# Where the late updates of the residual stream are made in a two-layer attention kernel

## What was changed

The updates of the 26 pairs 6 to 31 leave VectorE, their statistics stay. GpSimd makes each in two instructions, a multiplication of `ff` by `gain` in place and an addition to `X`. They stand in two places of its iteration: ahead of the rope sums, and between the first split of the maxima and the split of the keys. In iteration 0 these are 2 and 2 pairs, in iteration 1 they are 3 and 3, in iterations 2 to 9 one and one. VectorE keeps the statistics, each behind a wait for its pair's addition, at head steps moved to fit. GpSimd's program is written out up to iteration 11 in place of a loop from iteration 3 on.

```diff
--- before.py
+++ after.py
@@ -210,6 +210,7 @@
         f_tanh = sem("f_tanh")
         f_step = sem("f_step")
         f_upd = sem("f_upd")
+        late_upd = sem("late_upd")
         g_xn = sem("g_xn")
         g_xT = sem("g_xT")
         g_xTs = sem("g_xTs")
@@ -1048,6 +1049,11 @@
             e.wait_ge(f_upd, n + 1)
             vector_stats(e, n, ff_vec)
 
+        def late_stats(e, n):
+
+            e.wait_ge(late_upd, 2 * (n - FIRST_CHUNK) + 2)
+            vector_stats(e, n, ff_vec)
+
         def gain_norm(e, chunk, first, end):
 
             c = slice(first, end)
@@ -1083,14 +1089,16 @@
                 gain_norm(e, 1, FIRST_CHUNK, PAIRS)
             if n == -1 and h == 6:
                 gain_clip(e, 1, FIRST_CHUNK, PAIRS)
-            if n in (0, 1) and h % 3 == 1 and h < 15:
-                ff0_update(e, FIRST_CHUNK + 5 * n + h // 3)
+            if n == 0 and h in (5, 6, 14, 15):
+                late_stats(e, FIRST_CHUNK + (5, 6, 14, 15).index(h))
+            if n == 1 and h in (1, 5, 6, 13, 14, 15):
+                late_stats(e, FIRST_CHUNK + 4 + (1, 5, 6, 13, 14, 15).index(h))
             if n == 1 and h == 15:
                 vector_var(e, FIRST_CHUNK, SECOND_CHUNK, ff_vec, SECOND_CHUNK + NORM_STEPS)
             if n == 2 and h == 1:
                 vector_rstd(e, 6, FIRST_CHUNK, SECOND_CHUNK)
-            if 2 <= n < 10 and h in (3, 11):
-                ff0_update(e, SECOND_CHUNK + 2 * (n - 2) + h // 8)
+            if 2 <= n < 10 and h in (6, 14):
+                late_stats(e, SECOND_CHUNK + 2 * (n - 2) + h // 8)
             if n == 9 and h == 15:
                 vector_var(e, SECOND_CHUNK, PAIRS, ff_vec, PAIRS + 2 * NORM_STEPS)
             if n == 10 and h == 1:
@@ -1379,6 +1387,28 @@
                 nc.gpsimd.tensor_tensor(gated, relu_out, side[:, pair[1], :],
                                         ALU.mult).then_inc(s["gated"], 1)
 
+            def late_update(n):
+
+                e.wait_ge(f_step, 8 * 2)
+                nc.gpsimd.tensor_scalar(ff[:, n, :], ff[:, n, :], gain[:, n:n + 1], None,
+                                        ALU.mult).then_inc(late_upd, 1)
+                wait_apart(e, (late_upd, 2 * (n - FIRST_CHUNK) + 1))
+                nc.gpsimd.tensor_tensor(X[:, n, :], X[:, n, :], ff[:, n, :], ALU.add).then_inc(late_upd, 1)
+
+            def late_updates(r, part):
+
+                n = num(r) if isinstance(r[0], int) else -1
+                if n == 0:
+                    steps = ((0, 1), (2, 3))[part]
+                elif n == 1:
+                    steps = ((4, 5, 6), (7, 8, 9))[part]
+                elif 2 <= n < 10:
+                    steps = (10 + 2 * (n - 2) + part,)
+                else:
+                    steps = ()
+                for step in steps:
+                    late_update(FIRST_CHUNK + step)
+
             def iteration(r):
                 p1, p3, m1 = at(r, 1), at(r, AHEAD), at(r, -1)
                 if l == 0:
@@ -1392,14 +1422,16 @@
                     if r[1] == 2 and not isinstance(r[0], int):
                         add_unpacked(r[0])
                 else:
+                    late_updates(r, 0)
                     rot_sum("A", "q", p3, 0, q_rest)
                     rot_sum("B", "k", p3, 1, k_rest)
                     split("q", p3, Qp, q_rest, "q_mid", "q_parts")
                     split_max(e, nc.gpsimd, s, l, p1, 0)
+                    late_updates(r, 1)
                     split("k", p3, Kp, k_rest, "k_mid", "k_parts")
                     split_max(e, nc.gpsimd, s, l, p1, 1)
 
-            iterations(e, iteration, extra and (lambda n: extra(e, n)), last=(l == 0))
+            iterations(e, iteration, extra and (lambda n: extra(e, n)), last=(l == 0), loop_from=(1, 4)[l])
 
         def pool_prepare(e, n):
```

## What the kernel has to compute

```python
x = x + L0_xattn(layernorm(x), ctx, ..., 64)   # banded attention, 8 heads
x = x + L0_ffn(layernorm(x), weight, scale)    # the updates meant here
x = x + L1_xattn(layernorm(x), ctx, ...)       # full attention with rope
x = x + L1_ffn(layernorm(x), ...)

def L0_ffn(x, weight, scale):
    out = einsum('bln,nk->blk', x, weight) * scale
    v_norm = maximum(norm(out, axis=-1, keepdims=True), EPS)
    out = out * (tanh(v_norm) / (v_norm + EPS))
    o_norm = maximum(norm(out, axis=-1, keepdims=True), EPS)
    return out * minimum(0.99 / o_norm, 1.0)
```

## Where the time went without the edit

| | |
|---|---|
| time, median of 3 (lowest to highest) | 1335.5 us (1334.51 to 1337.08) |
| profiled execution, its own time | 1332.8 us |
| its span in the profile | 1331.0 us |
| TensorE matmul busy | 1259.3 us, 95% |
| VectorE (DVE) busy | 906.8 us, 68% |
| ScalarE (ACT) busy | 848.2 us, 64% |
| GpSimd (POOL) busy | 676.3 us, 51% |
| mean granted TensorE clock | 0.984 of full speed |

### One profiled run, no edit

The page is one execution under the profiler, slowest core; times in us unless marked ns, Lnnn a source line. Parts: engine busy times, 40 slices in busy tenths (PEclk is TensorE's granted clock), DMA queues, the critical chain, the costliest instruction groups (busy, mean ns, idle before and its releaser), DMA issues.

```text
span 1331.0 us, 35488 instructions
## 1 busy us (share of the span) xinstructions
PE 1259.3 (95%) x11100; PEld 836.7 (63%) x11100; DVE 906.8 (68%) x1924; ACT 848.2 (64%) x1849; POOL 676.3 (51%) x1169
## 2 busy tenths in 40 slices
PE   6999999999999998768899999999999989999998
PEld 3667676767766765544565656666666546666665
DVE  6878878887888873659999988888888842111110
ACT  2566777767777775556888888888888853222111
POOL 4577788787878765055455445555555211000000
PEclk9999999999999998988999999999999999999999
DMA  8554555445544430033444444444454400000000
GB/s 208 121 135 106 117 119 117 103 117 116 116 113 112 102 85 6 13 80 89 93 105 94 96 95 103 112 103 101 103 113 99 85 2 16 16 16 16 16 16 32
DMA packets 90486, 113.34 MB, mean 85 GB/s; under 512 B 13971, under 2 KB 80275, under 8 KB 82739
## 3 DMA queue, kind: packets, MB, share of 16 engines
q1 hardware_dynamic: 89216, 111.25, 36.3%
q10 hardware_dynamic: 1206, 1.29, 0.3%
HBM read 18.66 MB, written 4.19 MB: 17 GB/s over the span
## 4 chain that ended last, share of the span: by engine, by line
PE 72%; DVE 9%; POOL 6%; issue 4%; ACT 3%; DMA 3%; SPq 1%; POOLq 0%; ACTq 0%; DVEq 0%
PE bank L477 13%; PE bank L437 12%; PE bank L453 11%; PE bank L699 8%; PE bank L690 8%; PE bank L435 5%; DVE row_max L1131 5%; POOL probs L1355 4%; PE bank L489 4%; PE bank L541 2%; PE bank L508 2%; DMA Ks<-Ks 1%; PE bank L648 1%; PE bank L518 1%; PE bank L529 1%
## 5 line engine op out<-in xcount | busy, mean ns | idle before, releaser
L1131 DVE TENSOR_REDUCE row_max<-bank 128x2 f32<-128x384 f32 (+1 forms) x1024 | 597.7, 616 | 110.5 <-PE bank L437 106.2
L735 ACT ACTIVATE probs<-bank 128x384 f32<-128x384 f32 (+1 forms) x1024 | 536.8, 542 | 162.2 <-PE bank L453 151.5
L437 PE MATMUL bank<-Ks,Qs 96*128 96x192 bf16 (+1 forms) x2048 | 372.1, 263 | 15.1 <-DVE row_max L1131 8.8
L453 PE MATMUL bank<-Qs,Ks 128*128 128x192 bf16 (+1 forms) x2048 | 365.6, 260 | 13.5 <-ACT probs L735 12.4
L1355 POOL TENSOR_SCALAR_AFFINE_SELECT probs<-probs 128x256 f32<-128x256 f32 (+1 forms) x512 | 259.3, 530 | 98.7 <-ACT probs L735 78.3
L437 PEld LDWEIGHTS bank<-Ks,Qs 96*128 96x128 bf16 x2048 | 186.7, 99 | 125.8 <-DVE row_max L1131 39.4
L477 PE MATMUL bank<-probs,V 128*32 128x192 f32 (+1 forms) x4096 | 248.3, 360 | 7.2 <-POOL probs L1355 5.9
L453 PEld LDWEIGHTS bank<-Qs,Ks 128*128 128x128 bf16 x2048 | 185.7, 97 | 45.4 <-ACT probs L735 31.7
L435 PE MATMUL bank<-band,ident 128*128 128x384 bf16 x512 | 168.6, 329 | 1.4 <-DMA Ks<-Ks 1.0
L477 PEld LDWEIGHTS bank<-probs,V 128*32 128x32 f32 x4096 | 107.3, 109 | 87.2 <-issue 43.8
L1292 DVE TENSOR_TENSOR X<-bank,X 128x256 f32 (+1 forms) x32 | 13.6, 424 | 185.6 <-PE bank L699 185.6
(11 more groups left out here) (114 smaller groups left out, 1614.3 us busy)
## 6 DMA issues: line engine op xcount, KB each, us to landing
Ks<-Ks SPq DMA_DIRECT2D x64, 576.0 KB
Qs<-Qs SPq DMA_DIRECT2D x128, 192.0 KB
Qs<-Qp SPq DMA_DIRECT2D x192, 64.0 KB
Ks<-Kp SPq DMA_DIRECT2D x192, 64.0 KB
X<-in_x SPq DMA_DIRECT2D x4, 1024.0 KB, 13.4
side<-in_ctx_crossed SPq DMA_DIRECT2D x32, 128.0 KB, 2.1
side<-in_ctx SPq DMA_DIRECT2D x32, 128.0 KB, 2.1
out<-X SPq DMA_DIRECT2D x8, 512.0 KB, 3.0
```

The lines of the kernel that those rows point to most:

```text
L437: last = nc.tensor.matmul(dst[:, blk * win:(blk + 1) * win], Qs[0:SHIFT_ROW, pair[1], h, blk * P:(blk + 1) * P], Ks[0:SHIFT_ROW, pair[1], ...
L453: last = nc.tensor.matmul(dst[:, blk * win:(blk + 1) * win], Ks[:, pair[1], h, blk * P:(blk + 1) * P], Qs[:, pair[1], h, start(blk):start( ...
L735: nc.scalar.activation(probs[:, h % 8, 0:2 * win], exp_bank[h % 2][:, 0:2 * win], ACT.Exp, scale=SCALE).then_inc(s["exped"], 1)
L1131: nc.vector.tensor_reduce(row_max[:, pair[1], h // HEADS, 0, h % HEADS * 2:h % HEADS * 2 + 2], bank_of(pair, h)[:, 0:2 * win].rearrange("p ...
```

## Expected

TensorE was taken to bound the loop, VectorE iterations 0 and 1. Gains of 4.9 us (iterations 2 to 9) and 2.9 us (iteration 0), less 0.5 us, made 7.3 us: 1328 us, range 1322 to 1335 us.

## Timing with the edit

| | before | after |
|---|---|---|
| time, median of 20 runs | 1335.92 us | 1333.28 us |
| lowest to highest | 1334.26 to 1338.42 us | 1331.0 to 1336.3 us |
| profiled execution, its own time | 1332.8 us | 1332.9 us |
| its span | 1331.0 us | 1331.2 us |
| VectorE / GpSimd busy | 906.8 / 676.3 us | 896.9 / 719.6 us |

The account below looks back on a forecast made before the run.

Parts of the forecast that it names:

- TensorE is the bound of the loop, VectorE's two updates make the difference of 0.81 us an iteration: Iterations 2 to 9: 15.50 us each against the loop's 14.69, TensorE-bound; VectorE's two updates with statistics explain the difference.
- Iterations 2 to 9 give 4.9 us: Iterations 2 to 9: moving updates off VectorE returns most of 0.81 us each, say 0.6 us times 8.
- Iteration 0 falls from 18.1 to 15.2 us, and gives 2.9 us: Iteration 0: VectorE, the bound with five updates, loses 0.64 us of work per update, 2.9 us in all.
- Iteration 1 is the weak place and gives back some 3.4 us: Iteration 1: GpSimd's six updates and the rest make 17.3 us; all its 2.9 us lost, perhaps 0.5 more.
- An update costs GpSimd 1.53 us, by the nearest rows: GpSimd, per moved update: about 0.85 + 0.68 us; in iterations 2 to 9, 3.1 us on top of 8.1.
- The way to 1345 us: Ten iterations: slower GpSimd additions, or late split and statistics holding TensorE, cost some 1.2 us each, ending at 1345; slower 0.09.

## Looking back

### Why the prediction missed

Forecast were 7.3 us, from 1335.5 to 1328 us, with a chance of 0.78 for a gain of over 0.2%. Measured were 2.6 us over 20 runs each, 1335.92 to 1333.28 us, ratio 0.9981 with an interval of 0.9975 to 0.9988. The direction was right, and so was the place where TensorE would be the bound again. The size was not, one step failed in sign, and two causes were missing from it. Even the direction owes something to luck: the change also writes out nine iterations of GpSimd's program, at no price in the forecast, and that alone, with every update still on VectorE, gave a ratio of 0.9985 (0.9975 to 0.9996). The whole change is not clearly better than this. In the traces, moving the updates gave 2.32 us in iterations 2 to 9 and took 2.15 us ahead of them.

The main cause of the small gain is that GpSimd, given ten updates in iterations 0 and 1, became the engine that sets the pace there. From the `xn` of iteration -1 to that of iteration 2 the kernel took 50.24 us, 2.15 us more than the 48.09 us of before, against 3.82 us gained in the seven iterations from 2 to 9. With the ten left on VectorE and only the later 16 moved, that stretch took 47.82 us. With the ten moved but their multiplications left out, so that GpSimd had some 0.98 us less of each and all waits stood as they were, it took 47.18 us.

- **TensorE is the bound of the loop, VectorE's two updates make the difference of 0.81 us an iteration.** The first half is right: TensorE stayed at 99.8 of 100 us, and the iterations with updates could be brought to the loop's 14.7 us. The second was incomplete. The forecast took the mean of 0.64 us for the work of an update, but an update takes 0.47 us with no GpSimd instruction beside it; in these iterations the two took 0.78 and 0.65 us, as each began while a GpSimd instruction was running and ended 0.28 us after it. That is 0.49 us an iteration that was no work. Writing out GpSimd's program, which shifted the GpSimd subtraction beside the first of them by some 0.25 us, made iterations of 15.25 us out of 15.50 with all updates still on VectorE, and a ratio of 0.9985 (0.9975 to 0.9996) by itself.
- **Iterations 2 to 9 give 4.9 us.** Measured were 3.82 us from iteration 2 to 9, 0.55 us an iteration where 0.6 was said, over seven intervals, not eight (and 0.6 times 8 is 4.8, not 4.9). 1.50 us of them belong to the written-out program; moving the updates brought 2.32 us more. The rest was lost to a new collision: in these iterations the statistics pushed `xn` to where GpSimd's rope sum was just starting, and `xn` took 0.92 us in place of 0.40. With the statistics put behind `xn` the seven iterations took 102.75 us in place of 104.44, at 14.7 us each, and the kernel 1328.95 us, a ratio of 0.9957 (0.9944 to 0.9970).
- **Iteration 0 falls from 18.1 to 15.2 us, and gives 2.9 us.** This step failed. Iteration 0 to 1 took 15.78 us in before, not 18.1, with VectorE busy for 15.57 of them: I added five updates to the work of a loop iteration, but the attention's update of an earlier pair and its statistics (0.47 + 0.43 us) don't occur there yet, and the five updates took 0.47 to 0.57 us, 0.51 in the mean, not 0.64. These two account for some 1.6 of the 2.3 us. And it didn't fall but rose to 17.24 us, since I put GpSimd's load to iteration 1 alone. From 609.22 to 646.1 us GpSimd had one idle entry, of 0.58 us at 614.80, so the updates of iteration 0 were carried as delay into iteration 1, where VectorE waited 2.89 us for an addition. With the multiplications left out this iteration took 14.68 us.
- **Iteration 1 is the weak place and gives back some 3.4 us.** The place was right, and iteration 1 to 2 took 18.68 us in before, near the 18.1 said; it rose to 19.78 us. Iteration -1 to 2 as a whole was forecast at 2.4 us less (2.9 from iteration 0, 0.5 lost in 1) and measured at 2.15 us more; this 4.5 us makes up nearly all of the 4.7 us by which the sum missed.
- **An update costs GpSimd 1.53 us, by the nearest rows.** It costs 1.72 us from start to start: the multiplication with a gain for each row took 0.92 us, not 0.85, the addition 0.73, not 0.68, and 0.08 us passed between them. The two in iterations 2 to 9 fitted, as said: GpSimd's wait ahead of the rope fell from 1.72 to 0.20 us. The way to 1345 us, slower additions or late statistics in each of ten iterations, was priced at 1.2 us each, which would be 1347 us; the additions were slower by 0.05 us, and iterations 2 to 9 gave back more than they lost.
- **TensorE's clock** was in no term of the sum. In 610 to 660 us its mean was 0.91 of 2.4 GHz in the change and 1.00 in before; it fell after TensorE, behind VectorE's wait for GpSimd, had been busy for only 4.37 us of 622 to 628 us. Over all runs, the three kernels with the ten full early updates on GpSimd had a mean clock of 0.9805 to 0.9811, the other complete ones (before, the later 16 alone, the written-out program alone) 0.9831 to 0.9844. The Trainium skill, "TensorE: Matmul & The Clock Gate", section "What's actually happening", states that the array's clock is halved when the engine has been idle; that the low clock followed the wait agrees with it. From iteration -1 to 2 TensorE had the same matmuls as in before and was busy for 44.65 us in place of 42.55, at a mean clock of 0.83 in place of 0.90, with the same idle time. Against the kernel without the multiplications, which needs 3.06 us less there (47.18 us, 42.88 of them busy, clock 0.86), 1.77 us is longer busy time and 1.29 us more idle time. By this split the slower clock costs no less than the waits. No run holds the clock fixed, and a busy time of TensorE can hold some waiting, so this split is an estimate.

What stays open: in the profiled executions iteration 9 to 10 took 17.32 to 17.53 us in before and with the later 16 alone, and 18.77 to 20.11 us in the other five, at a granted clock of 0.91 or less in place of 1.00 for 760 to 780 us. The end of the attention took 65.21 us in before and 63.5 to 63.6 us in the six others. The kernel that only wrote out GpSimd's program shows both, so neither needs a moved update; but the kernel with the later 16 alone is written out too and took 17.32 us there. With one profile each, whether the two differences belong to that program or fall by chance can't be said. Open is also why iteration 1 to 2 took 19.32 us with the multiplications left out, against 18.68 us in before.

### What to carry to other kernels

When work moves to an engine that is half idle, add it up iteration by iteration and carry over what doesn't fit: GpSimd's mean of 51% before the change said nothing of the 37 us in which its timeline then had a single idle entry, of 0.58 us, and the first iterations of a pipeline differ from its loop. VectorE and GpSimd can't be scheduled apart from each other: look in the trace for a VectorE instruction whose time differs from one place to another (here 0.47, 0.53, 0.65 and 0.78 us for the same update) and for what GpSimd runs beside it; here a swap of two VectorE instructions gave 1.69 us in the trace, more than half of the 2.6 us of the whole change. And when a change also alters a program's form (a loop written out), test that form alone before crediting the rest: here it came to a ratio of 0.9985 against 0.9981 for everything.

### What the runs showed of the hardware

- Two kinds of VectorE instruction were held until a GpSimd instruction beside them had ended. `xn`, a `tensor_scalar` of 128x256 in float32, begun up to 0.07 us ahead of GpSimd's sum, ended 0.14 to 0.16 us after it and took 0.91 to 0.95 us, against 0.40 alone. The update, a `scalar_tensor_tensor` with two SBUF inputs, begun while a GpSimd instruction ran, ended some 0.28 us after it: 0.78, 0.65 or 0.53 us, against 0.47 alone. When `xn` began 0.16 us ahead it kept its 0.40 us, 696.21 to 696.61 us, and GpSimd's sum, begun at 696.37, took 0.83 us in place of 0.73. Row maxima read from PSUM beside the same GpSimd instructions kept their pace, 2.47 us for four.
- On GpSimd a gap of 0.18 to 0.20 us stands in the loop ahead of dependent instructions whose wait takes a register's value and is followed by a semaphore increment. It is gone in the program written out, which has neither. A wait on a register's value without the increment showed 0.08 us, as written out. In each of six iterations the following subtraction came 0.25 us earlier against VectorE's update, and the update's collision was shorter by as much.
- TensorE's granted clock stayed at 1.00 through 622 to 628 us, in which the engine was busy for 4.37 of 6.00 us, and had a mean of 0.66 in the 5 us that followed. In the kernel without the multiplications, where it was busy throughout the 6 us, the mean was 1.00 in the following 5 us too.
